# Units in two halves of six chunks, with all head preparation and weight splitting moved into the attention rounds

## What was changed

- A unit goes in two halves of six chunks: six chunks of scores with other items only after the second and the fourth of them, then the three pairs of the half in a row. Before, a pair of chunks took turns with other items, and two pairs came after every fourth chunk.
- The matmuls of a maximum contract over 64 rows in place of 128: the high part of the query alone, for even heads in rows 0 to 63 and for odd heads in rows 64 to 127.
- All 16 heads are prepared in the rounds of the front (48 steps there before 42), and VectorE's last step of a head comes one step later.
- The feed-forward's gate and up weights are split in high and low parts by GpSimd in the self attention's rounds, in place of ScalarE and VectorE in the first units; their loads are cut in 8 and alternate with those of the heads.
- The copy of the query's high part goes by a DMA in place of VectorE; the reading of the query comes at the end of the unit.
- The reciprocal of the sums is written in place in PSUM, and the normalised context has two places, by the slot's parity.
- In the opening there are more filler matmuls (`FILL_TURN`, `FILL_QUERY`, `FILL_MAX`).

```diff
-        ctxn = [b[0][:].rearrange("p n c t -> p (n c t)") for b in (expq, reluq)]
+        ctxn = [[b[i][:].rearrange("p n c t -> p (n c t)") for b in (expq, reluq)] for i in range(2)]
...
-        PREP_EARLY = 3 * (HX - 2)
+        PREP_EARLY = 3 * HX
...
-        FILL_TURN, FILL_QUERY, FILL_MAX, FILL_ROW, FILL_CHUNK = 4, 2, 1, 4, 4
+        FILL_TURN, FILL_QUERY, FILL_MAX, FILL_ROW, FILL_CHUNK = 6, 6, 3, 4, 4
...
+        def unit_items(U):
+            between = [maxima_of(U + 1, 1, 2) + extras(U, 0), extras(U, 1), maxima_of(U + 1, 5, 6) + extras(U, 2), extras(U, 3)]
+            items = maxima_of(U + 1, 0, 1)
+            for half in range(2):
+                n, g = U * NCH + CHUNKS * half, U * PAIRS + HALF_PAIRS * half
+                for k in range(0, CHUNKS, 2):
+                    items.append(("chunk", n + k, 0))
+                    if half == 0 and k == 0 and U > 0:
+                        items.append(("context", U - 1, 0))
+                    items.append(("chunk", n + k + 1, 0))
+                    if k < CHUNKS - 2:
+                        items += between[2 * half + k // 2]
+                        items += [("query", U + 2, 0)] if (half, k) == (1, 2) and U + 2 < NU else []
+                if half == 0:
+                    items += maxima_of(U + 1, 2, 4)
+                else:
+                    items += [("row", U + 1, 0)] if U + 1 < NU else []
+                    items += [("query_read", U + 2, 0)] if U + 2 < NU else []
+                items += [("pair", g + k, 0) for k in range(HALF_PAIRS)]
+                items += maxima_of(U + 1, 4, 5) if half == 0 else []
+                if 2 * U + half in ROTATE_HALVES:
+                    items.append(("rotate", 0, HALF * 4 + ROTATE_HALVES.index(2 * U + half)))
             return items
...
         def opening():
...
-            items = ends[:1] + [("turn", 0, 0)] + late + prep[:1] + [("query", 0, 0)] + ends[1:] + prep[1:2]
-            for k in range(MAXIMA):
-                items += maxima_of(0, k, k + 1) + prep[2 + k:3 + k]
-            return items + [("row", 0, 0), ("query", 1, 0)] + [("chunk", 0, 0), ("chunk", 1, 0)]
+            items = ends[:1] + late[:1] + [("turn", 0, 0)] + late[1:] + [("query", 0, 0), ("query_read", 0, 0)]
+            items += maxima_of(0, 0, 2) + [("query", 1, 0), ("query_read", 1, 0)] + maxima_of(0, 2, MAXIMA)
+            return items + [("row", 0, 0)] + ends[1:]
...
-                        for s in range(2):
-                            h = 2 * heads + s
-                            last = mm(out[0:T, s, 0:hi - lo], q_hl[i % 2][:, h * T:(h + 1) * T], keyT_hi[j][:, lo:hi])
+                        for s, q in enumerate((q_hl[i % 2][0:LAT, :], q_odd[i % 2][LAT:P, :])):
+                            last = mm(out[0:T, s, 0:hi - lo], q[:, heads * T:(heads + 1) * T],
+                                      keyT_hi[j][s * LAT:(s + 1) * LAT, lo:hi])
...
+            def split_weights(n):
+                need(pool, "kT1_sb", SLOTS - 1)
+                pool.wait_ge(sem("late_weights"), 16 * len(late_loads))
+                high, low, w = split_piece(n)
+                G.tensor_scalar(w, w, WSCALE, 1.0, ALU.mult, ALU.mult).then_inc(sem("w_scaled"), 1)
+                pool.wait_ge(sem("w_scaled"), n + 1)
+                G.tensor_copy(high, w).then_inc(sem("w_high"), 1)
+                pool.wait_ge(sem("w_high"), n + 1)
+                G.tensor_tensor(low, w, high, ALU.subtract).then_inc(sem("w_split"), 1)
```

More of the change, by code:

```diff
@@ L281, in decoder_kernel @@
         prob = [prob_ring[:, i, :, :] for i in range(4)]
-        drec = sb("drec", [P, HU])
         psums_of = [score_room[:, 2 * i:2 * i + 2, :] for i in range(2)]
-        ctxn = [b[0][:].rearrange("p n c t -> p (n c t)") for b in (expq, reluq)]
+        ctxn = [[b[i][:].rearrange("p n c t -> p (n c t)") for b in (expq, reluq)] for i in range(2)]
         xTf = sb("xTf", [P, DC, 2 * T], F16)
@@ L346, in decoder_kernel @@
                         (w_norm, a["L1_attn_w_norm"].to_broadcast([T, D]))]
-        late_loads = [(w_f1g[:], a["L1_ffn_w_gate"].rearrange("(c p) e -> p c e", p=P)),
-                      (w_f1u, a["L1_ffn_w_up"].rearrange("(c p) e -> p c e", p=P)),
-                      (w_f1d[:], a["L1_ffn_w_down"].rearrange("(c p) e -> p c e", p=P))]
+        late_loads = [(dst[:, c, :], a[name][c * P:(c + 1) * P, :]) for dst, name in
+                      ((w_f1g, "L1_ffn_w_gate"), (w_f1u, "L1_ffn_w_up")) for c in range(DC)]
+        late_loads += [(w_f1d[:, c:c + 2, :], a["L1_ffn_w_down"][c * P:(c + 2) * P, :].rearrange("(c p) e -> p c e", p=P))
+                       for c in range(0, FC, 2)]
         ROTATE_AT = [FRONT[FRONT.index(first) + n] for first in (("x0", H0 // HPB - 1, "turn"), ("a1", 0, "turn"))
@@ L431, in decoder_kernel @@
         MAXIMA = UH // 2 * NPIECE
-        MAX_AT = (0, 1, 3, 4, MAXIMA, MAXIMA, MAXIMA)
+        CHUNKS = NCH // 2
         def maxima_of(U, lo, hi):
[L435 to L443, removed]
-            j, u = divmod(U, UNITS)
[L445 to L487, removed]
@@ new lines, in maxima_of, with extras @@
+            return [("max", U, k) for k in range(lo, hi)] if U < NU else []
+        HALF_PAIRS = PAIRS // 2
+        ROTATE_HALVES = range(1, 17, 2)
+        KEYS_AT = ((0, 2), (1, 0), (1, 3))
+        def extras(U, at):
+            j, u = divmod(U, UNITS)
+            extra = []
+            if at == 1 and U >= 1:
+                extra.append(("sums", U - 1, 0))
+            if j < SLOTS - 1:
+                if (u, at) in KEYS_AT:
+                    extra.append(("keys", j + 1, KEYS_AT.index((u, at))))
+                if (u, at) == (2, 1):
+                    extra.append(("turn", j + 1, 0))
+            if j > 0:
+                full = j < SLOTS - 1
+                if (u, at) == (0, 3):
+                    extra += [("out", j - 1, 0), ("ln5", j - 1, 0)]
+                if (u, at) == (1, 1):
+                    extra.append(("ln5_end", j - 1, 0))
+                if (u, at) == (1, 2):
+                    extra.append(("flip", j - 1, 0))
+                if full and u == 2 and at in (0, 2):
+                    extra += [("gate", j - 1, at // 2), ("up", j - 1, at // 2)]
+                if full and (u, at) == (2, 3):
+                    extra.append(("down", j - 1, 0))
+                if full and (u, at) == (3, 0):
+                    extra.append(("final", j - 1, 0))
+                if full and (u, at) == (3, 2):
+                    extra.append(("final_end", j - 1, 0))
+            return extra
@@ L488, in unit_items @@
             return items
         SPLITS = 2 * DC * 2
-        SPLIT_AT = [u * PAIRS + p for u in range(UNITS) for p in (PAIRS - 2, PAIRS - 1)]
+        SPLIT_AT = {(("a1", n, "turn"), SLOTS - 1): n for n in range(SPLITS)}
         def split_piece(n):
@@ L498, in split_piece @@
             return [w_f1s[which][low][:, c, lo:hi] for low in range(2)] + [(w_f1g, w_f1u)[which][:, c, lo:hi]]
-        NORM_AT = {(0, 5): "ln5", (1, 0): "ln5_end", (2, 2): "final", (2, 4): "final_end"}
         def opening():
@@ L505, in opening @@
             ends = [("front_end", j, 0) for j in range(SLOTS)]
-            prep = [("prep", n, 0) for n in range(PREP_EARLY, 3 * HX)]
-            items = ends[:1] + [("turn", 0, 0)] + late + prep[:1] + [("query", 0, 0)] + ends[1:] + prep[1:2]
-            for k in range(MAXIMA):
-                items += maxima_of(0, k, k + 1) + prep[2 + k:3 + k]
-            return items + [("row", 0, 0), ("query", 1, 0)] + [("chunk", 0, 0), ("chunk", 1, 0)]
+            items = ends[:1] + late[:1] + [("turn", 0, 0)] + late[1:] + [("query", 0, 0), ("query_read", 0, 0)]
+            items += maxima_of(0, 0, 2) + [("query", 1, 0), ("query_read", 1, 0)] + maxima_of(0, 2, MAXIMA)
+            return items + [("row", 0, 0)] + ends[1:]
         def tail():
             i, j = SLOTS - 2, SLOTS - 1
-            return [("sums", NU - 1, 0), ("gate", i, 0), ("up", i, 0), ("out", j, 0), ("ln5", j, 0), ("gate", i, 1),
+            return [("context", NU - 1, 0), ("out_begin", j, 0), ("sums", NU - 1, 0), ("gate", i, 0), ("up", i, 0), ("out", j, 0), ("ln5", j, 0), ("gate", i, 1),
                     ("up", i, 1), ("ln5_end", j, 0), ("flip", j, 0), ("down", i, 0), ("gate", j, 0), ("final", i, 0),
@@ L518, in tail @@
                     ("final_end", j, 0)]
-        ITEMS = opening() + [x for g in range(NPAIR) for x in unit_items(g)] + tail()
+        ITEMS = opening() + [x for U in range(NU) for x in unit_items(U)] + tail()
         norm_order = [item for item in ITEMS if item[0] in XNORMS]
@@ L538, in released @@
                 eng.wait_ge(sem("dve_read"), dve_count[item])
-        switch = ITEMS.index(("front_end", SLOTS - 1, 0))
-        prepared = ITEMS.index(("prep", 3 * HX - 1, 0))
+        switch = max(at for at, item in enumerate(ITEMS) if item[0] == "front")
         HEAD_BANK = 3
@@ L552, in decoder_kernel @@
             if item in numbers and item not in bank_of or item[0] == "out_begin":
```

(95 more changed lines are left out.)

## The program it belongs to

```python
# cross attention of layer 1: H=16, K=128, D_C=64, D_CQ=192, R=64
q_hk = (hidden_q @ Wq.T).reshape(b, s, H, K)
q_big = jnp.einsum('bshk,hkq->bshq', q_hk, w_kc_q)
kv_rope = kv_c * cos[None] + _rotate_half(kv_c) * sin[None]
q_r = jnp.einsum('bshq,hqr->bhsr', q_big, W_qr)
k_r = jnp.einsum('bld,hdr->bhlr', kv_rope, W_kr)
scores = jnp.einsum('bhsr,bhlr->bhsl', q_r, k_r)
attn = jax.nn.softmax(scores, axis=-1)
ctx_c = jnp.einsum('bhsl,bld->bhsd', attn, kv_rope)
ctx_lat = jnp.einsum('bhsd,hkd->bshk', ctx_c, w_kc_kv)
out = ctx_lat.reshape(b, s, H * K) @ Wo.T
# feed-forward of layer 1
gated = jax.nn.silu(x @ w_gate.T) * (x @ w_up.T)
out = gated @ w_down.T
```

## The kernel as it stood

| | before |
|---|---|
| median of 3 runs | 529.81 us (529.32 to 532.3) |
| the profiled execution | 532.67 us; the slowest core's span in it 530.9 us |
| mean granted TensorE clock of the cores | 0.984 to 0.998 of full speed |
| PE (TensorE matmul) busy | 483.3 us, 91% of the span |
| PEld (TensorE weight load) busy | 346.0 us, 65% |
| DVE (VectorE) busy | 339.5 us, 64% |
| ACT (ScalarE) busy | 231.1 us, 44% |
| POOL (GpSimd) busy | 257.2 us, 48% |
| chain that ended last, by engine | PE 69%, DVE 11%, ACT 10%, issue 5% |
| ACT exponentials, 224 | 100.7 us, 467 ns each |
| POOL additions of probabilities, 63 of one form | 120.0 us, 1905 ns each |
| DVE maxima, 96 | 108.0 us, 1156 ns each |
| PE matmuls for the maxima, 192 | 56.8 us busy, 377 ns each |

### Its profile

The page is one execution under the profiler, slowest core; times in us unless marked ns, Lnnn a source line. Parts: engine busy times, 40 slices in busy tenths (PEclk is TensorE's granted clock), DMA queues, the critical chain, the costliest instruction groups (busy, mean ns, idle before and its releaser), DMA issues.

```text
span 530.9 us, 10693 instructions; the slowest of 8 cores (526.1 to 530.9 us)
## 1 busy us (share of the span) xinstructions
PE 483.3 (91%) x4138; PEld 346.0 (65%) x4138; DVE 339.5 (64%) x655; ACT 231.1 (44%) x638; POOL 257.2 (48%) x253
## 2 busy tenths in 40 slices
PE   3989899897999999888999889999999999999995
PEld 2956568785777676655556556776667766666574
DVE  1486857467558677864678777658767587576142
ACT  1723443124445565323545564445544355354411
POOL 9055501124394430010787786519756277586601
PEclk9999999999999999986999999999999999999998
DMA  7960000002112221370000000000000000000000
GB/s 209 289 156 1 2 1 1 0 3 70 36 36 70 70 71 50 93 238 0 1 2 11 5 2 1 1 8 17 1 0 2 5 19 1 1 2 2 2 1 15
DMA packets 13756, 19.86 MB, mean 37 GB/s; under 512 B 2523, under 2 KB 9976, under 8 KB 13578
## 3 DMA queue, kind: packets, MB, share of 16 engines
q1 hardware_dynamic: 13706, 19.18, 12.7%
HBM read 18.20 MB, written 0.41 MB: 35 GB/s over the span
## 4 chain that ended last, share of the span: by engine, by line
PE 69%; DVE 11%; ACT 10%; issue 5%; POOL 2%; DMA 1%; SPq 0%; ACTq 0%; DVEq 0%; POOLq 0%
PE psum L634 66%; ACT prob_ring L1025 3%; ACT probsT L1025 2%; PE psum L732 2%; DMA a_bo<-in_L_attn_bo 1%; ACT parts L1025 1%; DVE xf_tok L1251 1%; DVE q_hl L1482 1%; DVE pmax L1491 1%; PE psum L674 1%; ACT q_hl L1025 1%; DVE stat L1243 1%; ACT out_w L1025 1%; PE psum L846 1%; DVE kblock L1426 0%
## 5 line engine op out<-in xcount | busy, mean ns | idle before, releaser
L1025 ACT ACTIVATE prob_ring<-psum 120x400 f32<-120x400 f32 (+2 forms) x224 | 100.7, 467 | 156.9 <-PE psum L634 155.2
L1645 POOL TENSOR_TENSOR scores<-scores,prob_ring 120x800 f32<-120x800 f32 x63 | 120.0, 1905 | 28.0 <-ACT prob_ring L1025 23.3
L1491 DVE TENSOR_REDUCE pmax<-psum 100x2 f32<-100x960 f32 (+1 forms) x96 | 108.0, 1156 | 25.6 <-PE psum L634 25.5
L634 PE MATMUL psum<-prob_ring,ctx_tok 120*64 120x200 f32 (+1 forms) x768 | 75.6, 339 | 0.0
L634 PE MATMUL psum<-q_hl,hid 128*120 128x400 f16 (+1 forms) x192 | 67.7, 352 | 6.9 <-ACT prob_ring L1025 2.3
L634 PEld LDWEIGHTS psum<-prob_ring,ctx_tok 120*64 120x64 f32 (+1 forms) x768 | 50.8, 136 | 20.9 <-issue 7.6
L634 PE MATMUL psum<-hid,q_hl 128*100 128x480 f16 (+1 forms) x192 | 56.8, 377 | 6.5 <-DVE pmax L1491 2.0
L634 PEld LDWEIGHTS psum<-q_hl,hid 128*120 128x120 f16 (+1 forms) x192 | 25.2, 131 | 40.0 <-ACT prob_ring L1025 20.3
L1645 POOL TENSOR_TENSOR scores<-prob_ring 121x800 f32<-121x800 f32 x16 | 30.1, 1884 | 43.7 <-ACT prob_ring L1025 43.4
L634 PE MATMUL psum<-q_hm,kblock 65*121 65x400 f16 (+1 forms) x144 | 48.0, 334 | 0.0
L634 PE MATMUL psum<-ones,ident_b 128*128 128x256 bf16 x296 | 43.3, 281 | 0.0
(11 more groups left out here) (187 smaller groups left out, 872.9 us busy)
## 6 DMA issues: line engine op xcount, KB each, us to landing
prob_ring<-in_head_w SPq DMA_DIRECT2D x16, 288.0 KB, 3.1
f_W<-in_L_ffn_W SPq DMA_DIRECT2D x2, 1024.0 KB, 11.1
prob_ring<-in_head_w SPq DMA_DIRECT2D x16, 96.0 KB, 3.2
ctx_tok<-in_ctx SPq DMA_DIRECT2D x4, 360.0 KB
a_weights<-in_a_weights SPq DMA_DIRECT2D x1, 1024.0 KB
prob_ring<-in_head_w SPq DMA_DIRECT2D x16, 64.0 KB, 3.2
f_W<-in_L_ffn_w_gate SPq DMA_DIRECT2D x1, 1024.0 KB, 7.7
a_weights<-in_L_ffn_w_up SPq DMA_DIRECT2D x1, 1024.0 KB, 10.6
```

The source lines that it names most:

```text
L634: return nc.tensor.matmul(out, lhsT, rhs, start=start, stop=stop)
L1025: return nc.scalar.activation(out, in_, func, **kw)
L1491: V.tensor_reduce(pmax[:, 2 * heads:2 * heads + 2, piece:piece + 1], w[0:T, :, 0:chunk_at((piece + 1) * CPIECE) - chunk_at(piece * CPIECE) ...
L1645: G.tensor_tensor(psums[0:K, :, :], old[0:K, :, :], prob[g % 4][0:K, :, :], ALU.add)\
```

## Timing with the edit

Slower: a run takes 7.3% more time than it did.

The changed kernel takes 570.46 us (median of 4 runs, 567.9 to 571.76) against 531.03 us of the kernel before beside it: a ratio of 1.073 (95% interval 1.064 to 1.082). It is 39 us slower.

The account below looks back on a forecast made before the run. In the units TensorE's own work was taken as the limit (busy 39.67 of 40 us). 530 - 18 (maxima) - 7 (opening) + 3 (rounds) + 2 (stalls) = 510, with fewer gaps 507 us; range 494 to 522.

Parts of the forecast that it names:

- GpSimd's splitting and the query's DMA have slack: Rounds and units: GpSimd's weight splitting and the DMA copy of the query have time to spare; no us counted for them.
- each of the 90 maxima inside the units gives up 0.20 us: Units: if a maximum's two 64-row matmuls on different rows overlap, each of 90 maxima saves 0.20 us, 18 us.
- about 13 us: 7 us less: Opening, query to first chunk: without head preparation, six reductions and the query's round trip set it; 20 us before.
- give back about 3: Self attention's rounds: the six head steps moved there cost about 3 us, since TensorE is nearly full there too.
- I count 2 us lost in all: Units: six chunks in a row wait for two score banks, up to 1 us a unit, less savings; 2 us lost.
- The other side named in the prediction: Units: different-row matmuls don't overlap, score-bank waits cost 1 us a unit, eating the opening's gain: 536 us; slower had chance 0.09.

## Looking back

### Why the prediction was wrong

**The measured outcome.** The kernel became 39 us slower because stops of TensorE in the self attention's rounds cost it the clock. In the changed kernel it stopped 3.69 us for GpSimd's key blocks, its clock fell to 0.50 in that stop and stayed there for 82 us, with TensorE busy nearly all the while. Holding GpSimd alone, in the kernel before, made a stop of 4.8 us and took the time from 529.94 to 571.9 us. With the split of the changed kernel waiting only for the loads that it reads, the time went from 570.46 to 559.78 us. With VectorE's last head step back in its place as well, it went to 538.04 us. Together this gave back 32 of the 39 us. That the second part works through TensorE's waits for that step (0.94 and 1.96 us, at or just behind which the clock fell) is read from the traces; the run shows only what the step's place is worth.

The size fits. In the last of these kernels one core kept its clock at 1.00 through the rounds and reached the first query of the opening at 230.2 us. The slowest core of the changed kernel reached it at 265.8 us, 35.6 us later, with 82 us at half clock and a stop of 3.69 us. So a microsecond at half clock cost about 0.4 us. With GpSimd held, 85 us at half clock and the stop of 4.8 us put the first query 38.4 us behind the kernel before (267.2 us, against a median of 228.8 us over its cores), which gives 0.4 us again.

**The step that failed: "GpSimd's splitting and the query's DMA have slack".** GpSimd does have spare time in the rounds, and with the wait corrected the splitting itself delayed no key block. What was not looked at is what the split waits for: all eight late loads, four of them not its own, in a queue where each stands behind the load of a head that waits for an earlier head's use. GpSimd takes its work in order, so it passed this wait on to what stood behind it, the key blocks that TensorE needs. The prediction also priced TensorE's stops by their own length, and the instruction that VectorE does one step later (with the split corrected it made TensorE wait 0.94 and then 1.96 us) not at all, though a clock of 0.63 stood in the rows of the kernel before, in the opening.

**The largest term was 0 and not 18 us: "each of the 90 maxima inside the units gives up 0.20 us".** Matmuls on different rows do overlap; both start together. But most maxima stand alone between matmuls of full height, and there the pair took 0.42 us against 0.41 us for two full-height ones: what the overlap gives is lost ahead of the pair (0.09 us) and behind it. With this part alone the kernel before took 533.8 us, 0.5% more; on cores at full clock the units got 0.8 us shorter (241.3 against 242.1 us), and not 18. The comparison was with multiplications by the keys, sixteen passes in 1.57 us, a run of like matmuls, and was carried over to single ones.

**The opening: "about 13 us: 7 us less".** The size came out on the slowest core. From first query to first chunk it takes 13.6 us in place of 20.0, and to the first "row" 12.1 us in place of 17.8. But of these 5.7 us most is the clock and not the preparation that moved away. In the kernel before, only two cores fell to half clock there; the other six took 13.6 to 13.8 us. At full clock the new opening gained about 1.6 us. In the changed kernel the clock held at 1.00 in the opening; which part of the change keeps it up (more filler matmuls, no waits for the preparation) no run separates.

**The rounds: "give back about 3".** In the kernel with both causes of stops removed, the core whose clock stayed at 1.00 comes to the first query at 230.2 us, and the cores of the kernel before at 228.1 to 229.8 us (median 228.8). So the added work costs about 1.4 us. On the slowest core it is 235.0 us; the rest there goes with 10 us at half clock.

**The stalls in the units: "I count 2 us lost in all".** They were under-sized, and in the wrong place. Waits for the exponentials came to 1.1 us in the changed kernel. The query's low part cost 10.9 us, because its reading and its first use came close together. With the first maximum put behind two chunks the time fell by 10.0 us. In this order the units, from first "row" to sixteenth, take 235.1 to 238.1 us on the eight cores, against 242.1 to 242.7 in the kernel before, so the units of the change have some worth that it does not show as made. How much of it is the order in halves, and how much the splitting and the copy that left the units, no run separates. What it brings anew is that TensorE waits for GpSimd's additions, 4.4 us in the changed kernel and 7.7 us in this order, and 0 before.

The other side named in the prediction (536 us, by matmuls that don't overlap and waits for score banks) had the maxima's lack of gain, though by another reason, but neither the clock nor the size.

### What to carry to other kernels

Before work is moved to an engine with spare time, list what it waits for there and who stands behind it in the same stream: a wait on a counter shared with other loads is a wait on all of them. A short stop of TensorE can cost far more than its length, by the time at half clock after it, here some 40 us for a stop of 4 to 5 us; so read the granted clock by stretches, first of all in the stretches that the change seems not to touch. In these runs small matmuls on separate rows gained nothing when a pair stood alone; look for several in a row before counting on them.

### What the runs showed of the hardware

- The half clock stayed while TensorE was busy: 70.75 of 72 us at 0.50 in the changed kernel, 80.19 of 82 us with GpSimd held, 49.60 of 50 us with the split's wait corrected. The Trainium skill, page "TensorE: Matmul & The Clock Gate", section "What's actually happening", says that the default is throttled and activity releases it. The fall at a stop agrees with this, the long stay under full work does not, and here the measurement decides. What ends it these runs don't settle: eight cores with the same program and nearly the same timing came back at times 30 us apart.
- Whether a short wait brings the clock down is not settled by its length. With the split's wait corrected, all eight cores waited 0.94 us at 186 to 188 us; seven fell to 0.50 and one stayed at 1.00 until behind a later wait of 1.96 us. In the kernel before, TensorE waited 1.6 us in the opening on all eight cores, and two fell. Nor did the busy share ahead of it tell: TensorE was busy 8.84 of 10 us (175 to 185 us) where the clock then fell, and 8.83 of the same 10 us in the kernel with the head step back, where it stayed at 1.00 to 215 us.
- A pair of 64-row matmuls between full-height ones took 0.42 to 0.43 us, as two full-height ones in a row do (0.41 us). Two such pairs in a row took 0.63 us, counted in the same way (410.46 to 411.09 us in the changed kernel, with multiplications by the keys behind them).
